# Layer norms and the query/key split moved between VectorE, ScalarE and GpSimd in a two-layer attention and expert kernel

### What does this kernel compute?

```python
def _layernorm(x, axis=-1, eps=1e-05):
    m = jnp.mean(x, axis=axis, keepdims=True)
    v = jnp.var(x, axis=axis, keepdims=True)
    return (x - m) / jnp.sqrt(v + eps)
# layer 0
h = _layernorm(x) * (1 + ca) + sa
x = x + ga * attention0(h)              # q, k, v with bias; softmax(q k^T / sqrt(8) + position bias) v; out projection
h = _layernorm(x) * (1 + cb) + sb
x = x + gb * experts0(h)                # top 2 of 8 experts, 128 -> 512 -> 128, relu
# layer 1
h = _layernorm(x) * (1 + ca) + sa
xn = _layernorm_1e6(h) * ln_scale + ln_bias            # the inner norm
x = x + ga * (attention(xn) + xn)
h = _layernorm(x) * (1 + cb) + sb
xr = h * rsqrt(mean(h * h) + 1e-6) * rms_w              # the rms norm
x = x + gb * experts1(xr)               # top 1 of 8, silu
```

### Which lines change?

- The outer norms `first_norm`, `second_norm` and the rms norm go from VectorE (`tensor_scalar` on 128x128) to ScalarE (`activation` on 128x128 with a scale and a bias column). VectorE works out the bias column, minus mean times reciprocal deviation, in one 128x2 instruction (`shift_of`). The inner norm of layer 1 stays on VectorE.
- The query and key products go to `Bp[0]` and not to `M0`. Until the split has read them the second score pass uses `Bp[1]` for chunks 1, 2 and 3.
- The split had a copy on ScalarE (`read_qk`) and four 128x512 instructions on GpSimd. Now ScalarE writes the high part straight from PSUM, VectorE subtracts it from the products (`remainder`), ScalarE writes the middle part and GpSimd the low part.
- The query scale of the softmax is multiplied into the weights once, at setup.

```diff
+BUFFER = (0, 1, 1, 1, 0, 1, 0, 1)
+HOLD = 4
...
 # GpSimd
-            def split_qk(b, k, u):
-                pool.wait_ge(qk_f32.handle, qk_f32.after(b))
...
-                ch.link(pool.tensor_tensor(p[:, :, 0, :], qk[:, :, :], one, ALU.mult))
-                ch.link(pool.tensor_tensor(rem[:, :, :], qk[:, :, :], p[:, :, 0, :], ALU.subtract))
-                ch.link(pool.tensor_tensor(p[:, :, 1, :], rem[:, :, :], one, ALU.mult))
-                pool.tensor_tensor(p[:, :, 2, :], rem[:, :, :], p[:, :, 1, :], ALU.subtract).then_inc(split.handle, 1)
+            def low_part(b, k, u):
+                pool.wait_ge(qk_mid.handle, qk_mid.after(b))
+                pool.tensor_tensor(parts[u][:, :, 2, :], rem[:, :, :], parts[u][:, :, 1, :], ALU.subtract)\
+                    .then_inc(split.handle, 1)
...
 # ScalarE
+            def normed(x, scale, dst, sig, bias=None):
+                for t in range(NT):
+                    if bias is None:
+                        ins = act.activation(dst[:, t, :], x[:, t, :], ACT.Copy, scale=scale[:, t:t + 1])
+                    else:
+                        ins = act.activation(dst[:, t, :], x[:, t, :], ACT.Identity, bias=bias[:, t:t + 1],
+                                             scale=scale[:, t:t + 1])
...
-            def read_qk(b, k, u):
+            def high_part(b, k, u):
                 act.wait_ge(qk_proj.handle, qk_proj.after(b))
...
+                src, dst = Bp[0][:, 0, :, :], parts[u][:, :, 0, :]
                 if l:
-                    ch.mark(act.activation(qk[:, 0, :], m[:, 0, :], ACT.Identity, scale=q_scale[:, 1:2]))
-                    ins = act.activation(qk[:, 1, :], m[:, 1, :], ACT.Copy)
+                    ins = act.activation(dst, src, ACT.Copy)
                 else:
...
+                    ch.mark(act.activation(dst[:, 0, :], src[:, 0, :], ACT.Identity, bias=qs_bias[:, 0:1]))
+                    ins = act.activation(dst[:, 1, :], src[:, 1, :], ACT.Identity, bias=qk_bias[:, 1:2])
+                ins.then_inc(qk_high.handle, 1)
+
+            def mid_part(b, k, u):
+                act.wait_ge(qk_rem.handle, qk_rem.after(b))
+                act.activation(parts[u][:, :, 1, :], rem[:, :, :], ACT.Copy).then_inc(qk_mid.handle, 1)
...
                 chunk(1)
-                step(read_qk, 1)
+                step(high_part, 1)
                 chunk(2)
+                layer(0, first_norm, 2)
                 layer(1, first_rsqrt, 2)
                 step(max_rows, -1, 1)
+                step(mid_part, 1)
                 chunk(3)
                 step(values, 0)
+                layer(1, first_norm, 2)
...
                 chunk(4)
+                if l and at(-2):
+                    second_norm(*held(at, -2))
...
                 chunk(6)
+                if l == 0 and at(-2):
+                    second_norm(*held(at, -2))
                 layer(1, inner_rsqrt, 2)
                 layer(1, rms_rsqrt_of, -2)
+                if l and at(-2):
+                    rms_norm(*held(at, -2))
...
 # VectorE
+            def shift_of(mv, rs, dst, sig):
+                dve.scalar_tensor_tensor(out=dst[:, :], in0=mv[:, :, 0], scalar=-1.0, in1=rs[:, :], op0=ALU.mult,
+                                         op1=ALU.mult).then_inc(sig.handle, 1)
...
+            def remainder(b, k, u):
+                dve.wait_ge(qk_high.handle, qk_high.after(b))
+                dve.wait_ge(split.handle, split.after(b - 1))
+                src, high = Bp[0][:, 0, :, :], parts[u][:, :, 0, :]
+                if l:
+                    ins = dve.tensor_tensor(rem[:, :, :], src, high, ALU.subtract)
+                else:
+                    ch.mark(dve.scalar_tensor_tensor(out=rem[:, 0, :], in0=src[:, 0, :], scalar=qs_bias[:, 0:1],
+                                                     in1=high[:, 0, :], op0=ALU.add, op1=ALU.subtract))
+                    ins = dve.scalar_tensor_tensor(out=rem[:, 1, :], in0=src[:, 1, :], scalar=qk_bias[:, 1:2],
+                                                   in1=high[:, 1, :], op0=ALU.add, op1=ALU.subtract)
+                ins.then_inc(qk_rem.handle, 1)
...
-                layer(0, first_norm, 2)
+                layer(0, first_shift, 2)
...
                 maxima(6, 1)
+                step(remainder, 1)
                 group(0, choose_first, -3)
                 rows(1, second_stats, -2)
-                layer(1, outer_norm, 2)
                 maxima(7, 1)
+                layer(1, first_shift, 2)
...
                 maxima(9, 1)
+                layer(1, second_shift, -2)
+                layer(1, modulate_rows, 2)
...
-                rows(1, second_norm, -2)
...
+                layer(0, second_shift, -2)
...
-                rows(0, second_norm, -2)
...
-                rows(1, rms_norm, -2)
...
 # TensorE
             def project_qk(b, k, u):
                 pe.wait_ge(h_ready.handle, h_ready.after(b))
-                pe.matmul(M0[:, 0:S], wq[:, l, :], hT[u][:, :], start=True, stop=True)
-                pe.matmul(M0[:, S:2 * S], wk[:, l, :], hT[u][:, :], start=True, stop=True).then_inc(qk_proj.handle, 1)
+                pe.wait_ge(qk_rem.handle, qk_rem.after(b - 1))
+                pe.wait_ge(b_exp.handle, b_exp.after(b - 2, 1))
+                pe.matmul(Bp[0][:, 0, 0, :], wq[:, l, :], hT[u][:, :], start=True, stop=True)
+                pe.matmul(Bp[0][:, 0, 1, :], wk[:, l, :], hT[u][:, :], start=True, stop=True).then_inc(qk_proj.handle, 1)
...
-                pe.wait_ge(b_exp.handle, b_exp.after(b, c - 1) if c >= 2 else b_exp.after(b - 1, HH + c - 1))
+                if c == HOLD:
...
+                        pe.wait_ge(qk_rem.handle, qk_rem.after(hold))
+                else:
+                    last = [d for d in range(c) if BUFFER[d] == BUFFER[c]]
+                    pe.wait_ge(b_exp.handle, b_exp.after(b, last[-1] + 1) if last else b_exp.after(b - 1, HH + c - 1))
...
                 if at(-3):
-                    m0_read((qk_f32, 1))
                     gate(*at(-3))
```

More of the change, by code:

```diff
@@ L156, in build @@
         ident_b = sb("ident_b", [P, P], BF16)
+        scale_row = sb("scale_row", [P, 2, P])
         slope_ident = sb("slope_ident", [P, HH, P], BF16)
@@ L197, in build @@
         hT = [sb(f"hT{u}", [P, S]) for u in range(2)]
-        qk = sb("qk", [P, 2, S])
+        qk = sb("qk", [P, 2, D])
         rem = sb("rem", [P, 2, S])
@@ L214, in build @@
         rs2 = sb("rs2", [P, NT])
+        shift = [sb(f"shift{u}", [P, NT]) for u in range(2)]
+        shift2 = sb("shift2", [P, NT])
         xn2 = sb("xn2", [P, NT, D])
@@ L266, in build @@
         loads = [
-            (ident[:, :], a["ident"]), (ident_b[:, :], a["ident_b"].bitcast(BF16)), (slope_ident[:, :, :], a["slope_ident"].bitcast(BF16)),
+            (ident[:, :], a["ident"]), (ident_b[:, :], a["ident_b"].bitcast(BF16)),
+            (scale_row[:, :, :], a["scale_row"]), (slope_ident[:, :, :], a["slope_ident"].bitcast(BF16)),
             (dist[:, :], a["dist"].bitcast(BF16)), (before_tri[:, :], a["before_tri"].bitcast(BF16)), (ones_b[:, :], a["ones_b"].bitcast(BF16)),
@@ L343, in _ @@
                 ch.mark(dve.tensor_copy(run[:, :], region_row[:, :]))
+                ch.mark(dve.tensor_tensor(wq[:, :, :], wq[:, :, :], scale_row[:, :, :], ALU.mult))
                 ch.mark(dve.tensor_tensor(qs_bias[:, :], qk_bias[:, 0:1], q_scale[:, 0:1], ALU.mult))
@@ L405, in attention @@
 def attention(nc, l, g):
[L407 to L410, removed]
+    (X, XR, X1, st, mv, rs, xn, hT, rem, parts, stack, vals, mx, mneg, mrow, probs, heads, rsum, On, OnT, yT,
+     st2, mv2, rs2, shift, shift2, xn2, front_rows, back_rows, xb, qs_bias, h2, h3, h2T, eps_col, lg, rt, r1, sel, slot_in, token_ids, run) = (g[n] for n in (
+        "X XR X1 st mv rs xn hT rem parts stack vals mx mneg mrow probs heads rsum On OnT yT "
+        "st2 mv2 rs2 shift shift2 xn2 front_rows back_rows xb qs_bias h2 h3 h2T eps_col lg rt r1 sel slot_in token_ids run").split())
     A, Bp, M0, M1, M0b, ident, ident_b, slope_ident, dist = (g[n] for n in
@@ L453, in attention @@
     y_view = expert_out[0][0:2 * B * S, :].rearrange("(c b t p) d -> c b p t d", c=2, b=B, p=P)
-    stats, xn_ready, qk_f32, x1_ready, stats2, xn2_ready, logits_read, slots_ready, pos_read = signals(
-        "stats", "xn_ready", "qk_f32", "x1_ready", "stats2", "xn2_ready", "logits_read", "slots_ready", "pos_read")
-    sel_ready, w_den = signals("sel_ready", "w_den")
+    stats, xn_ready, x1_ready, stats2, xn2_ready, logits_read, slots_ready, pos_read = signals(
+        "stats", "xn_ready", "x1_ready", "stats2", "xn2_ready", "logits_read", "slots_ready", "pos_read")
+    sel_ready, w_den, shifted, shifted2 = signals("sel_ready", "w_den", "shifted", "shifted2")
     a_max, o_norm, m_split = signal("a_max", H), signal("o_norm", 2), signal("m_split", 2)
@@ L465, in attention @@
                                         signal("pv", 4), signal("o_T", 2))
-    split, h2_ready = signals("split", "h2_ready")
```

(79 more changed lines are left out.)

22 lines of the change are left out of this document (3 added, 19 removed).

### What does the profiler show before the change?

One profiled execution on the slowest core, in us unless ns is written; L12 is line 12 of the kernel. 1 busy time (PEld: TensorE's weight loads), 2 busy tenths in 40 slices (PEclk: granted clock), 3 DMA queues, 4 the chain that ended last, 5 costly groups with the idle time before them and its releaser, 6 DMA issues. The chain is left out here.

```text
span 2123.1 us, 43990 instructions
## 1 busy us (share of the span) xinstructions
PE 1614.7 (76%) x14050; PEld 1145.8 (54%) x14050; DVE 1540.6 (73%) x4940; ACT 1002.2 (47%) x1846; POOL 878.5 (41%) x932
## 2 busy tenths in 40 slices
PE   2388888888888863999981777777777777753996
PEld 1256555555656542999971444444444444433886
DVE  4378878888888743777753879889888988853664
ACT  0166566666665541222221455565565565541543
POOL 0123353544444432555552335454445454430544
PEclk9899999999999986999995899999999999986998
DMA  4333343343333313222226544554455554525543
GB/s 112 75 67 65 78 74 79 75 79 74 79 74 77 68 39 77 72 72 74 72 58 165 96 87 103 113 110 105 110 110 103 114 111 104 98 63 163 134 124 82
DMA packets 267468, 193.11 MB, mean 91 GB/s; under 512 B 26095, under 2 KB 257297, under 8 KB 266468
## 3 DMA queue, kind: packets, MB, share of 16 engines
q1 hardware_dynamic: 251880, 155.28, 34.7%
q0 software_dynamic: 15360, 35.03, 5.4%
HBM read 95.21 MB, written 53.18 MB: 70 GB/s over the span
## 5 line engine op out<-in xcount | busy, mean ns | idle before, releaser
L871 DVE TENSOR_REDUCE mx<-A 128x2 f32<-128x512 f32 x1024 | 685.6, 681 | 196.2 <-PE A L1131 170.3
L725 ACT ACTIVATE probs<-B 128x1024 f32<-128x1024 f32 x512 | 523.2, 1022 | 370.1 <-PE B L1151 188.8
L1131 PE MATMUL A<-stack 126*128 126x256 bf16 x2048 | 393.5, 281 | 139.5 <-DVE mx L871 110.9
L1151 PE MATMUL B<-stack 128*128 128x256 bf16 x2048 | 360.2, 278 | 64.6 <-DMA stack<-mrow 64.6
L1131 PEld LDWEIGHTS A<-stack 126*128 126x128 bf16 x2048 | 163.0, 99 | 302.3 <-DVE mx L871 205.6
L1169 PE MATMUL M<-probs,vals 128*32 128x256 f32 x4096 | 287.2, 397 | 27.5 <-DVE On L894 24.7
L1151 PEld LDWEIGHTS B<-stack 128*128 128x128 bf16 x2048 | 196.8, 101 | 122.4 <-DMA stack<-mrow 87.5
L626 POOL TENSOR_TENSOR h<-xn,back_rows 128x256 f32<-128x256 f32 x64 | 46.3, 724 | 496.6 <-DVE xn L826 496.6
L640 POOL DMA_INDIRECT gathered<-h,slot_in x192 | 187.1, 974 | 100.7 <-DVE slot_in L1017 52.1
L1580 PE MATMUL A<-w2s,hid 128*128 128x128 f32 x1792 | 219.6, 276 | 8.4 <-issue 8.4
L1580 PEld LDWEIGHTS A<-w2s,hid 128*128 128x128 f32 x1792 | 208.8, 192 | 12.8 <-issue 12.8
(11 more groups left out here) (181 smaller groups left out, 2510.9 us busy)
## 6 DMA issues: line engine op xcount, KB each, us to landing
stack<-parts SPq DMA_DIRECT2D x768, 64.0 KB
xt<-gathered SPq DMA_DIRECT2D x112, 132.0 KB, 2.2
probs<-gathered SPq DMA_DIRECT2D x40, 256.0 KB, 3.2
w<-in_w SPq DMA_DIRECT2D x4, 2048.0 KB, 10.0
back_rows<-mod_rows SPq DMA_DIRECT2D x64, 128.0 KB, 3.7
x_mid<-X SPq DMA_DIRECT2D x64, 128.0 KB, 2.4
hid<-expert_out SPq DMA_DIRECT2D x64, 128.0 KB
X<-in_x SPq DMA_DIRECT2D x32, 128.0 KB, 3.7
```

Source lines behind the costliest of these rows:

```text
L725: act.activation(probs[c % 4][:, :, :, :], Bp[c % 2][:, :, :, :], ACT.Exp, scale=EXP_SCALE[l][c // 4]).then_inc(b_exp.handle, 1)
L871: dve.tensor_reduce(mx[u][:, h, :], A[h % 2][:, :, :], AX.X, ALU.max).then_inc(a_max.handle, 1)
L1131: ins = pe.matmul(A[h % 2][:, t, :], stack[u][0:n, h, 0, t * P:(t + 1) * P], stack[u][0:n, h, 1, :], start=True, stop=True)
L1151: ins = pe.matmul(Bp[c % 2][:, j, t, :], stack[u][:, h, 1, t * P:(t + 1) * P], stack[u][:, h, 0, :], start=True, stop=(l == 1))
```

### What were the times without the change?

| | before |
|---|---|
| median of 3 runs | 2116.31 us (2114.59 to 2121.39) |
| profiled execution | 2124.9 us, span 2123.1 us |
| busy over the span | PE 76%, DVE 73%, ACT 47%, POOL 41% |
| stretch 100 to 740 us (attention, layer 0) | PE 556.5, DVE 521.7, ACT 389.5, POOL 274.0 of 640 us |
| stretch 1150 to 1900 us (attention, layer 1) | PE 563.7, DVE 632.5, ACT 419.2, POOL 329.9 of 750 us |

### What was expected?

VectorE was taken to set the pace for most of a layer 1 tick, TensorE to be fuller in layer 0. Gains of 38 us in layer 1 and 3 us in layer 0 sum to 41 us, giving 2075 us, range 2040 to 2118.

### Faster or slower?

About level: a run takes 0.33% less time than it did.

| | before | changed |
|---|---|---|
| median | 2117.52 us (2113.23 to 2124.84, 14 runs) | 2111.31 us (2101.55 to 2116.94, 14 runs) |
| ratio to before | | 0.9967 (95% interval 0.9954 to 0.9979) |
| profiled execution | 2124.9 us, span 2123.1 us | 2108.88 us, span 2107.1 us |

The change makes the kernel faster by 0.33%, about 7 us, where 41 us were forecast (2075 us, range 2040 to 2118 us). The time lies in the range, the gain is a sixth of the one forecast. The two profiled executions lie 16 us apart, more than the medians do, because the one of before is long for its kind (2124.9 against a median of 2117.5 us).

What follows compares the result with a forecast made beforehand.

Steps and rivals of the forecast that it cites:

- Faster than before: Whole kernel: faster by over 0.3%, chance 0.82; likeliest time 2075 us.
- VectorE sets the pace for most of a tick of layer 1: Layer 1 attention: VectorE fullest, 632 of 750 us busy, yet waiting 2.3 us a tick for scores.
- VectorE's terms in layer 1: Layer 1 attention: norms off VectorE, less remainder and shifts, net 1.3 us; with residual addition, 1.8 us a tick.
- The remainder: VectorE, layer 1: new subtraction over 128x512, sized by the maximum at 0.7 us a tick.
- The residual addition: VectorE, layer 1: 1.2 us beside GpSimd's split, 0.5 us expected back with three of four split instructions gone.
- The two shifts: VectorE, layer 1: two tiny added instructions, about 0.35 us a tick.
- I let two thirds through, 1.2 us, or 38 us over 32 ticks: Layer 1 attention: of 1.8 us a tick, two thirds shorten the kernel, since VectorE also waits for TensorE.
- Layer 0: Layer 0 attention, TensorE fuller: VectorE saves about 0.2 us net; gain put at 0.1 us a tick, 3 us.
- The wait of the gate: TensorE, layer 0: gate no longer waits for the copy of the products, 0.4 us a tick.
- the wait for the values: TensorE, layer 0: 0.7 us a tick, may grow with ScalarE's new work.
- The strongest way to the other side: Both layers: exponentials of chunks 1 to 3 delayed, 1 us a tick lost, about 2140 us; slower overall, chance 0.11.
- ScalarE's work: ScalarE: gains some 2.5 us a tick on 56 to 61% busy, bearable if nothing waits behind it.

### Why was the prediction right in its direction and wrong in its size?

**Main cause.** The change is a gain of 0.9% and a loss of 0.6%. The new split by itself takes the kernel to 0.9907 of before (0.9883 to 0.9932); the norms of layer 1 on ScalarE, with the order of VectorE that comes with them, take it back to 0.9967 (0.9954 to 0.9979). With these norms alone back on VectorE the kernel measured 0.9887 (0.9842 to 0.9931). What takes the time back is mostly a stop of TensorE of 2.3 to 2.7 us in every second tick of layer 1, waiting for a row maximum, and the granted clock of one half (1.2 GHz) for 3 to 7 us around and after it. Eight useless products put into the stop made the kernel 12 us faster (0.9908, 0.9891 to 0.9925), with the mean clock of layer 1 up from 0.92 to 0.97.

**Faster than before: right,** at 0.9967; the forecast of 2075 us asked for 0.98.

**VectorE sets the pace for most of a tick of layer 1: borne out for the kernel before, and no longer right after the change.** The kernel before with nothing but its modulation of the rows made late had the same kind of stops of TensorE (2.2 us) and a clock of 0.93 in place of 0.96, and its time stayed at 1.0000 (0.9988 to 1.0012).

**VectorE's terms in layer 1: 1.8 us a tick were expected, 1.25 us measured.** VectorE's work fell from 568.3 to 531.9 us in 650 us, 36.4 us over some 29 ticks. The remainder (0.68 us for 0.7) held. The residual addition gave back 0.77 us (1196 to 426 ns), not 0.5. The two shifts cost 0.93 us a tick and not 0.35, since one of them takes 0.81 us beside GpSimd's low part. The rest of the difference was not traced; the choice of experts, slower beside GpSimd, is part of it.

**The step that failed: "I let two thirds through, 1.2 us, or 38 us over 32 ticks".** In the traces layer 1 took 712.1 us after 711.9, so nothing came through. VectorE's wait for scores rose from 61 to 94.5 us in 600 us: the relief turned into waiting. The wait that VectorE had at the beginning of a tick was a sign that TensorE, the copy of the maxima on ScalarE and their transfer form a chain nearly as long. TensorE's own waits were read as if all would shrink with VectorE's work; none of them says how much slack the next limit leaves. With the rows modulated early and the stop filled at once, the clock was 0.97, VectorE had 537.5 us of work in 650 where the kernel with the split alone had 586.2, and the kernel was still at 0.9908: the norms taken off VectorE are worth nothing that can be measured beyond the split. How much of that is the old chain and how much is ScalarE's new load in it stays open: TensorE's wait for the transfer of the maxima is 41.3 us in that kernel, and 24.1 and 30.2 us in the two kernels with layer 1's norms on VectorE.

**Missed altogether: the order of VectorE.** The prediction counted what the moved lines cost, not what stands between two maxima once they are moved. The diff had it: `modulate_rows` behind the tenth maximum, next to the choice of experts. Moving this call back alone gave 0.9901 (0.9875 to 0.9927), 10 to 14 us better. A second part is the earlier second norm, by which GpSimd's modulation (two instructions of 0.72 us) falls on the choice and stretches instructions of 0.19 us to 0.4 to 0.76 us; with the rows moved back the stops were still 2.0 us long for that reason.

**Layer 0: 0.1 us a tick expected, 15 us in the stage measured** (677.9 to 662.8 us), 12 of it by the split alone (666.1 us). This term was too small by far as well, to the other side. The wait of the gate, 9.6 us in 500, went as said, but 6.4 us of it came back as a wait for VectorE to read the gate's logits, which the prediction did not have; the wait for the values (15.4, then 16.0 us) did not grow. The waits for maxima fell from 24.6 to 21.1 us. That the time per tick fell by more than these waits was not sized and stays open.

**The strongest way to the other side, exponentials of chunks 1 to 3 in one buffer held up by ScalarE's load: not what happened.** ScalarE's work rose by 2.1 us a tick, where 2.5 were expected (377.2 to 439.3 us in 650). The split alone, with the one buffer for chunks 1 to 3, is the faster part. Copying the maxima ahead of the rms norm on ScalarE changed nothing (0.9958, 0.9937 to 0.9979). But ScalarE's order is not free: with the rows modulated early, putting the second norm of layer 1 one chunk later on ScalarE took the kernel from 0.9901 to 1.0018.

**Not settled:** how the loss divides between the stop and the clock when the stop is only shortened. The rows modulated early gained as much as the useless products did, at a clock of 0.93 in their trace, and filling the shorter stop brought no more that could be measured. Nor is the stop before a score product all there is to the clock: it stood at half 24 times in 650 us, a mean of 0.91, in the kernel with the later second norm, where no such stop reached 1.5 us. The end of the program behind the last maximum is 255 to 259 us in all kernels with layer 1's norms on ScalarE, against 251 to 254 us in the others; no run isolates that.

### What carries over to other kernels?

Before putting a price on work taken from the fullest engine, look for the chain that comes next: if the fullest engine waits for the second at some place in each round, the relief may turn into more of that wait. When instructions move within an in-order engine, write down what stands between two results that another engine needs, not only the sum; and when a producer moves earlier, look at what its consumer then runs beside. Here a stop of TensorE cost 12 us through the clock alone once VectorE was relieved, and nothing before that.

### What did the runs show of the hardware?

- The granted clock halved within or behind stops of 2.0 to 2.7 us, and stayed at half for 3 to 7 us; four score products took 1.06 us and not 0.60. The Trainium skill says in "TensorE: Matmul & The Clock Gate", section "Part 1: The HAM clock gate", that "the default state is throttled, and activity releases the throttle"; the trace agrees, with 24 stretches at half clock in 650 us, and with 11 once eight useless products filled each of the stops that waited for a maximum.
- Stops that long are not needed for it: with the split alone no stop in 650 us of layer 1 exceeded 1.5 us, and the clock still stood at half 11 times, for 3 to 4 us each.
- VectorE instructions with two operands in SBUF took until GpSimd's instruction beside them had ended: a shift of 128x2 elements 0.81 us beside the low part of 1.16 us and 0.14 us alone, the residual addition of 128x256 1.20 us beside GpSimd's split and 0.43 us alone. A cast of 128x32 took 0.75 us for 0.18. Row maxima (0.68 us) and the products of `normalise` (0.27 us), with an operand in PSUM, kept their time beside such work, and so did the statistics of 128x128, which read one tile in SBUF (0.28 us). The Trainium skill says in "GPSIMD Engine Reference", section "8. Key points", that GpSimd shares its SBUF interfaces with VectorE, with contention for instructions in a 2-port mode or with two SBUF inputs; the traces agree, and the delay was the rest of GpSimd's instruction, however small the one on VectorE.
- Half clock was free while VectorE had its full work: 22 stretches at half clock in the one kernel and 13 in the other, at the same time of the whole, 1.0000 (0.9988 to 1.0012).
